# A graph layer in split fp32: one more chunk split, scores ahead of a sum, work moved between VectorE, GpSimd and ScalarE

**Profiler page.** One profiled execution on the slowest core, in us unless ns is written; L12 is line 12 of the kernel. 1 busy time (PEld: TensorE's weight loads), 2 busy tenths in 40 slices (PEclk: granted clock), 3 DMA queues, 4 the chain that ended last, 5 costly groups with the idle time before them and its releaser, 6 DMA issues.

```text
span 408.6 us, 6435 instructions
## 1 busy us (share of the span) xinstructions
PE 392.9 (96%) x2188; PEld 323.9 (79%) x2188; DVE 331.8 (81%) x558; ACT 242.5 (59%) x304; POOL 129.2 (32%) x96
## 2 busy tenths in 40 slices
PE   8999899999999999999999999999999999999991
PEld 8877588887888778888788877887788887888781
DVE  6999973999569985799848996599957998567875
ACT  2972585546855577447856477644784568553552
POOL 1006503066303543065130662126430552300112
PEclk9999999999999999999999999999999999999996
DMA  7744253223713345322641237132352125321011
GB/s 231 282 139 156 78 180 104 85 71 115 246 51 103 104 116 192 103 64 90 224 135 53 101 98 259 54 103 93 111 207 96 58 103 164 132 68 51 0 53 51
DMA packets 21824, 48.26 MB, mean 118 GB/s; under 512 B 2352, under 2 KB 11440, under 8 KB 21680
## 3 DMA queue, kind: packets, MB, share of 16 engines
q1 hardware_dynamic: 21808, 48.06, 35.4%
HBM read 43.85 MB, written 4.19 MB: 118 GB/s over the span
## 4 chain that ended last, share of the span: by engine, by line
PE 52%; DVE 31%; issue 14%; ACT 2%; DVEq 0%; POOL 0%; ACTq 0%; POOLq 0%
PE ps_m L386 22%; PE ps_c L444 11%; DVE a_f L929 6%; PE ps_n L414 6%; PE ps_n L418 4%; DVE gates L1086 3%; PE ps_s L398 3%; DVE stats L1097 3%; DVE gates L1081 2%; DVE ab L1036 2%; DVE a_lo L934 2%; DVE gates L1075 2%; PE ps_n L616 2%; DVE ab L1014 2%; PE ps_s L386 1%
## 5 line engine op out<-in xcount | busy, mean ns | idle before, releaser
L692 ACT ACTIVATE a_f<-ps_s 128x1024 f32<-128x1024 f32 x64 | 65.8, 1029 | 97.3 <-PE ps_s L398 96.7
L929 DVE TENSOR_TENSOR a_f<-a_f,adj_ring 128x1024 f32<-128x1024 f32 x64 | 80.0, 1249 | 38.4 <-ACT a_f L692 38.3
L444 PE MATMUL ps_c<-d_hi,w_hi 128*128 128x256 f32 x320 | 88.6, 285 | 3.8 <-DVE ab L1036 3.6
L444 PE MATMUL ps_c<-d_lo,w_hi 128*128 128x256 f32 x320 | 88.1, 283 | 0.0
L444 PE MATMUL ps_c<-d_hi,w_lo 128*128 128x256 f32 x320 | 88.1, 283 | 0.0
L444 PEld LDWEIGHTS ps_c<-d_hi,w_hi 128*128 128x128 f32 x320 | 59.2, 189 | 8.9 <-issue 4.1
L444 PEld LDWEIGHTS ps_c<-d_lo,w_hi 128*128 128x128 f32 x320 | 59.5, 189 | 2.2
L444 PEld LDWEIGHTS ps_c<-d_hi,w_lo 128*128 128x128 f32 x320 | 59.4, 189 | 1.0
L418 PE MATMUL ps_n<-a_f,msg 128*128 128x512 f32 x116 | 54.5, 592 | 0.0
L181 POOL TENSOR_TENSOR e_f<-h_f 128x520 f32<-128x520 f32 x7 | 12.0, 1719 | 125.6 <-ACT h_f L713 98.9
L398 PE MATMUL ps_s<-score_r,score_l 128*128 128x512 f32 x128 | 48.3, 458 | 1.7 <-ACT score_r L765 1.7
(11 more groups left out here) (233 smaller groups left out, 805.5 us busy)
## 6 DMA issues: line engine op xcount, KB each, us to landing
adj_ring<-adjT_in SPq DMA_DIRECT2D x64, 512.0 KB, 3.3
x_f<-xT_in SPq DMA_DIRECT2D x8, 512.0 KB, 3.9
x_gate<-xT_in SPq DMA_DIRECT2D x8, 512.0 KB, 4.7
out<-gates SPq DMA_DIRECT2D x32, 128.0 KB, 1.9
gates<-w_c_in SPq DMA_DIRECT2D x1, 1024.0 KB, 5.6
msg<-w_hh_in SPq DMA_DIRECT2D x1, 192.0 KB, 6.8
msg<-w_ih_in SPq DMA_DIRECT2D x1, 192.0 KB, 6.6
x_gate<-w_ih_in SPq DMA_DIRECT2D x1, 192.0 KB, 6.8
```

The costliest lines, as they stand in the source:

```text
L444: return pe.matmul(ps_c[:, at:at + T], w_at(w_lo if s == 2 else w_hi, k, t), (d_lo if s == 1 else d_hi)[:, d, t:t + T], start=begins, stop ...
L692: act.activation(a_f[c % ABUF][:], ps_s[:], ACT.Exp, scale=-1.0).then_inc(exp_done, 1)
L929: dve.tensor_tensor(a_f[c % ABUF][:], a_f[c % ABUF][:], adj_ring[:, c % SLOTS, :], ALU.mult).then_inc(masked, 1)
```

**Starting point.**

| what | before |
|---|---|
| time, median of 3 runs | 408.99 us (408.64 to 409.49) |
| profiled execution: its own time / its span | 410.9 us / 408.6 us |
| TensorE (PE) busy / its mean granted clock | 392.9 us, 96% / 0.992 |
| VectorE (DVE) busy | 331.8 us, 81% |
| ScalarE (ACT) busy | 242.5 us, 59% |
| GpSimd (POOL) busy | 129.2 us, 32% |
| one graph of the loop (from the low part of c to the next one) | 48.1 us |
| waits of the conv2 matmuls (L444) for y_inner (L1036), all graphs | 3.6 us in 6 times, longest 0.6 us |

**Reference program.**

```python
h = relu(bn1(conv1(x)))                      # 1 tap
x_conv = relu(bn2(conv2(h)) + x)             # 17 taps, 128 -> 128 channels
s = x @ w_se.T + b_se
dist = sq[:, :, None] + sq[:, None, :] - 2 * s @ s.T
A = exp(-dist) * adj
msg = relu(x @ w_msg.T + b_msg)
x_nmp = A @ msg                              # 1024 x 1024 x 128 per graph
r, z, n = gru_gates(concat(x_conv, x_nmp), x)
out = layernorm(x + (1 - z) * n + z * x)
```

**Modification.** Chunk 4 joins the split chunks (SPLIT and with it NS and RUN). In graphs after the first, the scores of chunks 2 to 5 are issued ahead of the sum chunk that came before them. `c_f` is gone: ScalarE makes the high part of c first and then rectifies `ab` in place, and the low part is taken from `ab`. The blend's first step goes into `x_gate`, without waiting for pre_n, at chunk 2 and no longer at chunk 3. The outer and both differences of h go from GpSimd to VectorE (chunks 4 and 5), the low part of the messages goes from chunk 6 to chunk 0 of the next graph, y_inner goes ahead of mask 7, and the first half of the normalisation goes from VectorE to ScalarE. The diff, with some of the context left out:

```diff
 KEEP_WARM = 10
-SPLIT = (0, 1, 2, 3, 6)
+SPLIT = (0, 1, 2, 3, 4, 6)
 NS = len(SPLIT)
...
         ab = sb("ab", [P, 4, T])
-        c_f = sb("c_f", [P, 4, T])
         c_hi = sb("c_hi", [P, N], F32R)
...
         y_out = g_z.rearrange("p (c d) -> p c d", c=NC)
-        outer_sums = c_f[:].rearrange("p r u -> p (r u)").rearrange("p (r m) -> p r m", r=2)
+        outer_sums = g_r.rearrange("p (r m) -> p r m", r=2)
         stats = sb("stats", [P, NC, 6])
...
                 if last:
-                    sp.wait_ge(p_set, b)
+                    sp.wait_ge(y_set, b)
                     load_x_gate(b)
...
+            EARLY = (2, 3, 4, 5)
...
                         mid = n0
-                    scores(b, c)
+                    if first or c not in EARLY:
+                        scores(b, c)
                     conv2(b, p, n0, mid, first)
...
                     conv2(b, p, mid, n1, first)
+                    if c + 1 in EARLY and not first:
+                        scores(b, c + 1)
                     if c > 0:
...
-            def c_full(n, prev):
+            def c_full(n):
+                act.wait_ge(c_hi_set, n + 1)
+                act.activation(ab[:], ab[:], ACT.Relu, bias=dv[:, SH2:SH2 + 1]).then_inc(c_f_set, 1)
+            def c_high(n, prev):
                 act.wait_ge(y_outer_set, n + 1)
-                if prev:
-                    act.wait_ge(c_lo_set, n)
-                else:
-                    act.wait_ge(w_sum_lo_set, 4)
-                act.activation(c_f[:], ab[:], ACT.Relu, bias=dv[:, SH2:SH2 + 1]).then_inc(c_f_set, 1)
-            def c_high(n, prev):
...
                     if c == NC - 1 and last:
-                        c_full(b, True)
                         c_high(b, True)
+                        c_full(b)
                     if c in (1, 2, 3) and not first:
...
                     if c == 0 and not first:
-                        c_full(b - 1, True)
                         c_high(b - 1, True)
+                        c_full(b - 1)
                         n_high(b - 1, True)
...
                         ee_high(b + 1, True)
+                    if c == 6 and not first:
+                        a_high(b, c)
+                    if c == 5 and not first:
+                        a_high(b, 4)
+                    if c == 7 and not last:
+                        both_operands(b + 1)
                     if c == 7 and first:
...
                         msg_high(b + 1, 1 - p, False)
-                    if c == 6 and not first:
-                        a_high(b, c)
-                    if c == 7 and not last:
-                        both_operands(b + 1)
-                    if c == 7 and first:
                         msg_parts_high(1 - p)
...
                     if c == 7 and not first and not last:
+                        norm_apply(b - 1, 0)
                         norm_apply(b - 1, 1)
...
                 if not first:
-                    dve.wait_ge(c_hi_set, n)
+                    dve.wait_ge(c_lo_set, n)
                 bank = (k + p) % 2 * BANK
...
             def c_low(n):
-                dve.wait_ge(c_hi_set, n + 1)
-                dve.tensor_tensor(by_four(c_lo[:]), c_f[:], by_four(c_hi[:]).bitcast(F32),
+                dve.wait_ge(c_f_set, n + 1)
+                dve.tensor_tensor(by_four(c_lo[:]), ab[:], by_four(c_hi[:]).bitcast(F32),
                                   ALU.subtract).then_inc(c_lo_set, 1)
...
                 dve.wait_ge(z_act, g + 1)
-                dve.wait_ge(pre_n_set, g + 1)
                 dve.wait_ge(xg_in, 16 * (g + 1))
-                dve.scalar_tensor_tensor(out=g_n, in0=g_z, scalar=3.0, in1=x_gate[:], op0=ALU.add,
+                dve.scalar_tensor_tensor(out=x_gate[:], in0=g_z, scalar=3.0, in1=x_gate[:], op0=ALU.add,
                                          op1=ALU.mult).then_inc(p_set, 1)
...
                 dve.wait_ge(q_set, g + 1)
-                dve.tensor_tensor(g_n, g_n, g_z, ALU.subtract).then_inc(y_set, 1)
+                dve.tensor_tensor(g_n, x_gate[:], g_z, ALU.subtract).then_inc(y_set, 1)
...
+                dve.wait_ge(msg_set, 1)
                 dve.tensor_tensor(outer_sums[:, 0:2], taps[:, 0:4:2], taps[:, 1:4:2], ALU.add).then_inc(w_step, 1)
...
                     y_mid(b, p)
+                if c == 7:
+                    y_inner(b, p)
                 mask(b, c)
...
                     w_sum_low(3)
+                    dve.wait_ge(h_f_set, b + 2)
+                    dve.wait_ge(e2_lo_set, b + 1)
+                    outer_differences(dve, b + 1)
                 if c == 5:
+                    dve.wait_ge(w_sum_lo_set, 4)
                     messages_and_s(b + 1, True, False)
                     score_rows(b + 1)
+                    dve.wait_ge(he_lo_set, b + 1)
+                    both_differences(dve, b + 1)
                 if c == 6:
                     gates_low()
-                if c == 7:
-                    y_inner(b, p)
-                    msg_low(b + 1, 1 - p)
...
                     norm_measure(b - 1, (0, NC))
-                if c in (1, 2, 3):
+                if c in (1, 2, 3, 5):
                     a_low(b, c - 1)
...
                 if c == 0:
+                    msg_low(b, p)
                     c_low(b - 1)
...
                     reset_n(b - 1)
+                    blend_x(b - 1)
                 if c == 3:
...
                     y_corners(b, p, 0, False)
-                    blend_x(b - 1)
                 if c == 4:
...
                         x_low(dve, b + 1, 1 - p)
+                    if c == 7:
+                        y_inner(b, p)
                     mask(b, c)
...
                     if c == 0:
+                        msg_low(b, p)
                         c_low(b - 1)
...
                         reset_n(b - 1)
+                        blend_x(b - 1)
                     if c == 5:
+                        a_low(b, 4)
                         messages_and_s(b + 1, True, True)
...
                         y_corners(b, p, 0, False)
-                        blend_x(b - 1)
                     if c == 4:
...
                         y_corners(b, p, 1, False)
+                        dve.wait_ge(h_f_set, b + 2)
+                        dve.wait_ge(e2_lo_set, b + 1)
+                        outer_differences(dve, b + 1)
                     if c == 5:
...
                         y_mid(b, p)
+                        dve.wait_ge(he_lo_set, b + 1)
+                        both_differences(dve, b + 1)
                     if c == 6:
...
                     if c == 6:
-                        msg_low(b + 1, 1 - p)
                         a_low(b, c)
-                    if c == 7:
-                        y_inner(b, p)
-                        norm_apply(b - 1, 0)
...
                 if not last:
-                    pool.wait_ge(h_f_set, b + 2)
-                    pool.wait_ge(e2_lo_set, b + 1)
-                    outer_differences(pool, b + 1)
-                if not last:
-                    pool.wait_ge(he_lo_set, b + 1)
-                    both_differences(pool, b + 1)
                     both_differences_low(pool, b + 1)
...
```

**Outcome.** About level: a run takes 0.41% more time than it did.

| what | before | after |
|---|---|---|
| time, median of 6 runs each | 409.08 us (408.59 to 409.49) | 410.76 us (410.39 to 411.44) |
| ratio, 95% interval | | 1.0041 [1.0029, 1.0052] |
| one graph of the loop (start of hn to the next start of hn) | 48.1 us | 48.5 us |
| TensorE waits for y_inner, all graphs | 3.6 us | none |
| TensorE waits for hn, all graphs | none | 7.2 us |

The kernel is slower by 0.4%, 1.7 us. The trace of before that stands above was taken in an execution of 410.9 us, 2 us above the usual one of that kernel; the last experiment shows where those 2 us lie (in the first graph), and that a graph of the loop is the same 48.1 us in both.

What follows compares the result with a forecast made beforehand. TensorE, busy 96% of the span, was taken to bound the kernel: 409.0 - 2.4 (chunk 4) - 3.6 (wait for y_inner) + 2.0 (hn) = 405.0 us, range 402.3 to 409.3.

Steps and rivals of the forecast that it cites:

- Chunk 4 split: TensorE's sum chunk 4 with its score pair: 0.34 us less in each of seven graphs, 2.4 us in all.
- The wait for y_inner goes: TensorE's wait of 0.54 us for VectorE's addition y_inner vanishes in six graphs, 3.6 us in all.
- hn costs about 0.3 us per graph: At the r gate TensorE needs hn with no slack; ScalarE's added work gives back some 2 us in all.
- Four more normalisation chunks on ScalarE: ScalarE gets 1.51 us more work just ahead of exponential 0 of the next graph, then c and hn.
- The differences on VectorE: VectorE ahead of y_inner: four differences cost about 2.6 us, 2 us of stretching ends; net about 1.4 us earlier.
- The strongest way to a slower kernel: VectorE's stretching not GpSimd's doing, y_inner 0.6 us later: 412.2 us; chance of slower by over 0.2%: 0.14.

Runs made afterwards that it cites:

- the last experiment: The kernel before the change, with nothing altered, traced once more: 408.85 us, ratio 0.9988 to before.

**Why the prediction was wrong: a saving on TensorE turned into a wait for hn.**

The main cause, shown: in each of six graphs TensorE now waits 1.2 us for hn, 7.2 us in all, and this eats what it saves. hn is the hidden-state term of the n gate: ScalarE has to read it out of the bank ps_m before TensorE can write the products of the r gate there. With nothing changed but the order in which ScalarE makes hn and the parts of n and c at the seam of two graphs (and VectorE the low parts of n and c), the same kernel took 402.8 us instead of 410.8 us, and the wait was gone.

- **Chunk 4 split, 0.34 us per graph for TensorE, 2.4 us in all.** The size was right: the sum chunk with its score pair takes 1.84 us where it took 2.18 us. The gain did not arrive. With chunk 4 unsplit again the kernel took 411.1 us against 410.8 us, so the split is worth 0.3 us here, within the spread of single runs (410.4 to 411.4 us): beside TensorE's saving ScalarE's stretch up to the copy of the differences was 0.3 us shorter without it (3.65 us against 3.96 us).
- **The wait for y_inner goes, 3.6 us in all.** It went to nothing, as said. But the prediction booked it as time in full. In the kernel before, hn was ready only 0.07 to 0.16 us before TensorE came to the r gate, although TensorE had lost 0.54 us to y_inner earlier in that graph. A TensorE that comes sooner waits for hn instead, unless hn comes sooner too.
- **hn costs about 0.3 us per graph, some 2 us.** This is the step that failed. It measured 1.2 us per graph, 7.2 us. The prediction had seen that hn had no slack, then let TensorE run 0.88 us ahead of it (0.34 for the chunk, 0.54 for y_inner) and charged only the lateness of hn itself. That lateness it had nearly right: hn comes 0.4 us later per graph (48.5 us from one hn to the next, where it was 48.1). The other 0.8 us are TensorE's own saving, turned into waiting. With 7.2 us in place of 2.0 us its sum gives 410.2 us.
- **What sets the time of hn** in the changed kernel is a closed loop: from hn TensorE's gates and VectorE's work on them up to the differences of h, ScalarE's copy of these, GpSimd's subtraction for their low part, VectorE's variance, GpSimd's root and shift, ScalarE's normalisation and its run up to hn. From 48.1 to 48.5 us the shares are, read from one graph of each kernel: hn to exponential 6 (chunk 6) 0.4 us shorter; from there to the end of the copy 0.3 us longer, of which 0.2 us is a wait for VectorE's differences; root and shift 0.3 us longer; normalisation to hn 0.1 us longer. In the kernel before this loop still had 1.30 us of idle ScalarE on it.
- **Four more normalisation chunks on ScalarE, just ahead of hn (four take 1.51 us).** Rightly named as the cost, and too cheap. Before, ScalarE stood idle for those 1.30 us until VectorE's y_outer came; the change made y_outer early, and then filled the gap and more with the four chunks. With them put back on VectorE alone the kernel took 405.0 us, 5.7 us less.
- **The differences on VectorE, paid for by 2 us of stretching that ends.** The stretching did end (the blend took 2.33 us and takes 1.22 us), but ending it gained nothing at the variance, which VectorE reached early in both kernels: its first operation there had to wait for another operation of GpSimd, the subtraction for the low part of the differences, which the change left where it was. With that one moved to VectorE, behind the variance, the kernel took 405.8 us, although VectorE then had more to do. The move of the differences itself cost time: they now end 0.2 us per graph later than ScalarE could copy them, and with them back on GpSimd the kernel took 408.9 us, 1.9 us less.
- **The strongest way to a slower kernel** was said to be that the stretching isn't GpSimd's doing, with y_inner late. Neither happened; the kernel got slower through hn. The range ended at 409.3 us, below the measured 410.8 us, since the one price that decided was seen and undersized.

Not tried alone: the scores ahead of a sum chunk, c rectified in place, and the early blend. The 0.3 us that GpSimd's root and shift take more is read from the traces, and its cause was not tested.

**What to carry to other kernels.**

Where a loop is pipelined over several engines, follow one value around until it comes back to the same instruction, and look at each link for idle time: a loop without any sets the period, and an engine that is 96% busy can still be led by it. Time saved on the busiest engine is booked only as far as the next value that it waits for comes earlier as well; a value that is ready 0.1 us ahead of the need is a limit, not slack. Ahead of moving work to a less busy engine, look at what that engine must deliver next, and put the value that is needed first at the head of its order.

**What the runs showed of the hardware.**

A VectorE operation that reads two tensors in SBUF does not run beside GpSimd's subtraction here, however short it is: the 8-column operation at the head of the variance ended 0.02 to 0.05 us after GpSimd in each of the seven traces that had both (237.86 after 237.84 us in the changed kernel, 237.60 after 237.57 with chunk 4 unsplit, 236.41 after 236.38 with the differences on GpSimd), taking 0.85, 1.78 and 0.88 us, and took 0.17 us once GpSimd's operation was gone. The Trainium skill states this in "SBUF — State Buffer", section "Summary: rules for kernel authors": with two SBUF inputs against a GpSimd operation that reads SBUF, "the second one to issue **fully blocks** until the first finishes"; the traces agree. It shows the other way round as well: GpSimd's shift (8 columns) took 0.81 us beside a mask and 0.20 us where VectorE was at y_inner, which reads PSUM. The profile shows such a block as a long operation and not as a wait, so the chain of waits puts the 0.85 us down to VectorE.
